# Edge messages of a graph kernel split into a float32r part and its rest, and summed by float32r matmuls

## The edit

The Relu is written as a float32r tile (`part` 0) in two halves of two steps each; VectorE makes the rest, max(product, 0) minus the float32r part, also as float32r (`part` 1), from the products in PSUM. Each product with the one-hot rows, now float32r too, becomes two, one for each part, summed in PSUM. In VectorE's order the column adds of group n-4 come first, then the rests of group n-3, then the one-hot rows of group n-2. The rows of column and tile numbers, held whole for the length of the program before, are loaded by each pass for its own groups; and the feature loads of the first 7 groups are issued between the table loads of the pass's start (before: those of the first 2).

```diff
@@ -166,8 +166,6 @@
         edge_w4 = sb("edge_w4", [P, DIM])
-        wcol_row = sb("wcol_row", [1, SLOTS], I32)
-        tile_row = sb("tile_row", [1, SLOTS], I32)
@@ -384,11 +382,9 @@
-                sp.dma_start(wcol_row[:], wcol_dram.rearrange("j p -> (j p)").unsqueeze(0)).then_inc(s_back, 16)
-                sp.dma_start(tile_row[:], tile_dram.rearrange("j p -> (j p)").unsqueeze(0)).then_inc(s_back, 16)
@@ -1083,11 +1079,13 @@
             EDGE_GROUPS = len(groups)
             if groups:
                 attr_ring = sb(f"attr_ring{layer}", [P, 2, SUPER], F32, tail)
-                onehot = sb(f"onehot{layer}", [P, 2, 2 * GROUP, EWIN], F32, tail)
-                edge_msg = sb(f"edge_msg{layer}", [P, GROUP, 2, DIM], F32, tail)
+                onehot = sb(f"onehot{layer}", [P, 2, 2 * GROUP, EWIN], F32R, tail)
+                edge_msg = sb(f"edge_msg{layer}", [P, 2, GROUP, 2, DIM], F32R, tail)
+                wcol_row = sb(f"wcol_row{layer}", [1, EDGE_GROUPS * GROUP], I32, tail)
+                tile_row = sb(f"tile_row{layer}", [1, EDGE_GROUPS * GROUP], I32, tail)
                 s_attr = [sem(f"s_attr{h}_{layer}") for h in range(2)]
-                s_ones, s_prod, s_msg, s_hot, s_sums, s_adds = sems(
-                    *(f"edge_{n}{layer}" for n in ("ones", "prod", "msg", "hot", "sums", "adds")))
+                s_ones, s_prod, s_msg, s_rest, s_hot, s_sums, s_adds, s_cells = sems(
+                    *(f"edge_{n}{layer}" for n in ("ones", "prod", "msg", "rest", "hot", "sums", "adds", "cells")))
             pieces = [slice(k, k + SPLIT) for k in range(0, SRCS, SPLIT)]
             NP = len(pieces)
             CHUNKS_HERE = GROUPS * NP
@@ -1101,6 +1099,12 @@
                 g, k = divmod(n, NP)
                 src = raw[:, g % 2].rearrange("p (u s n) -> p s u n", u=GWIN, s=SRCS)[:, pieces[k]]
                 return ring[:, n % CRING].rearrange("p s (u n) -> p s u n", u=GWIN), src
+
+            def message(part, half):
+                return edge_msg[:, part, 2 * half:2 * half + 2].rearrange("p r c d -> p r (c d)")
+
+            def products(half):
+                return banks[:, 2 + 2 * half:4 + 2 * half, 0:2 * DIM]
 
             with nc.Block() as block:
                 @block.sync
@@ -1120,9 +1124,10 @@
                     def load_features(e):
                         if e == 0:
                             sp.wait_ge(s_ones, 1)
+                            sp.wait_ge(s_cells, 32)
                         if e >= 2:
                             sp.wait_ge(s_prod, e - 1)
-                        at = groups[e] * GROUP
+                        at = e * GROUP
                         sp.reg_load(tile_regs, tile_row[0:1, at:at + GROUP])
                         for r in range(GROUP):
                             tile = sp.snap(tile_regs[r], min_val=0, max_val=TILES - 1)
@@ -1131,6 +1136,11 @@
 
                     with sp.If(is_sorted(sp) > 0):
                         tile_regs = [sp.alloc_register(f"tile{layer}_{k}") for k in range(GROUP)]
+                        if groups:
+                            cells = slice(groups[0] * GROUP, (groups[-1] + 1) * GROUP)
+                            for row, cells_of in ((wcol_row, wcol_dram), (tile_row, tile_dram)):
+                                sp.dma_start(row[:], cells_of.rearrange("j p -> (j p)")[cells].unsqueeze(0))\
+                                    .then_inc(s_cells, 16)
                         for k in range(NP):
                             if k >= TBUFS:
                                 sp.wait_ge(s_low, k - TBUFS + 1)
@@ -1141,10 +1151,10 @@
                             load_table(k)
                             if k < 2:
                                 load_raw(k)
-                                if groups:
-                                    load_features(k)
+                            if groups:
+                                load_features(k)
                         for n in range(CHUNKS_HERE):
-                            if 2 <= n < EDGE_GROUPS:
+                            if NP <= n < EDGE_GROUPS:
                                 load_features(n)
                             if n % NP == NP - 2 and n // NP + 2 < GROUPS:
                                 load_raw(n // NP + 2)
@@ -1163,8 +1173,8 @@
 
 
                                 act.wait_ge(s_prod, e + 1)
-                                nc.scalar.activation(edge_msg[:].rearrange("p r c d -> p r (c d)"),
-                                                     banks[:, 2:6, 0:2 * DIM], ACT.Relu).then_inc(s_msg, 1)
+                                for h in range(2):
+                                    nc.scalar.activation(message(0, h), products(h), ACT.Relu).then_inc(s_msg, 1)
                             if n < CHUNKS_HERE:
                                 act.wait_ge(s_raw[g % 2], 16 * (g // 2 + 1))
                                 if n >= CRING:
@@ -1193,7 +1203,9 @@
                             .broadcast_to([P, 2 * GROUP, EWIN]), ALU.is_equal).then_inc(s_hot, 1)
 
                     def add_sums(e):
-                        at = groups[e] * GROUP
+                        at = e * GROUP
+                        if e == 0:
+                            dve.wait_ge(s_cells, 32)
                         dve.reg_load(col_regs, wcol_row[0:1, at:at + GROUP])
                         dve.wait_ge(s_sums, e + 1)
                         for r in range(GROUP):
@@ -1203,6 +1215,12 @@
                                 dve.wait_ge(s_adds, e * GROUP + r)
                             v.tensor_tensor(part, part, bank[6 + e % 2][:, r * EWIN:(r + 1) * EWIN],
                                             ALU.add).then_inc(s_adds, 1)
+
+                    def low_parts(e):
+                        for h in range(2):
+                            dve.wait_ge(s_msg, 2 * e + h + 1)
+                            v.scalar_tensor_tensor(message(1, h), products(h), 0.0, message(0, h), ALU.max,
+                                                   ALU.subtract).then_inc(s_rest, 1)
 
                     with dve.If(is_sorted(dve) > 0):
                         if groups:
@@ -1219,10 +1237,12 @@
                                                 ALU.subtract).then_inc(s_low, 1)
                             if g and k == 4 and g <= GROUPS - 1:
                                 add_group(g - 1)
+                            if 0 <= n - 4 < EDGE_GROUPS:
+                                add_sums(n - 4)
+                            if 0 <= n - 3 < EDGE_GROUPS:
+                                low_parts(n - 3)
                             if 0 <= n - 2 < EDGE_GROUPS:
                                 make_onehot(n - 2)
-                            if 0 <= n - 4 < EDGE_GROUPS:
-                                add_sums(n - 4)
                         if layer == 0:
 
 
@@ -1263,15 +1283,16 @@
                         last.then_inc(s_prod, 1)
 
                     def sum_messages(e):
-                        pe.wait_ge(s_msg, e + 1)
                         pe.wait_ge(s_hot, e + 1)
+                        pe.wait_ge(s_rest, 2 * e + 2)
                         if e >= 2:
                             pe.wait_ge(s_adds, (e - 1) * GROUP)
                         for r in range(GROUP):
                             for c in range(2):
-                                last = nc.tensor.matmul(bank[6 + e % 2][:, r * EWIN:(r + 1) * EWIN],
-                                                        edge_msg[:, r, c, :], onehot[:, e % 2, 2 * r + c, :],
-                                                        start=(c == 0), stop=(c == 1))
+                                for part in range(2):
+                                    last = nc.tensor.matmul(bank[6 + e % 2][:, r * EWIN:(r + 1) * EWIN],
+                                                            edge_msg[:, part, r, c, :], onehot[:, e % 2, 2 * r + c, :],
+                                                            start=(c == part == 0), stop=(c == part == 1))
                         last.then_inc(s_sums, 1)
 
                     with pe.If(is_sorted(pe) > 0):
@@ -1284,7 +1305,7 @@
                         if layer == 0:
                             pe.wait_ge(s_found, 1)
                             if EDGE_GROUPS:
-                                pe.wait_ge(s_msg, EDGE_GROUPS)
+                                pe.wait_ge(s_rest, 2 * EDGE_GROUPS)
                             nc.tensor.matmul(bank[2][0:1, 0:1], col[:, 0:1], ones[:, 0:1], start=True,
                                              stop=True).then_inc(s_total, 1)
             tail.close()
```

More of the change, by code:

```diff
@@ L386, in _ @@
                 sp.wait_ge(s_back, 80)
-                sp.dma_start(wcol_row[:], wcol_dram.rearrange("j p -> (j p)").unsqueeze(0)).then_inc(s_back, 16)
-                sp.dma_start(tile_row[:], tile_dram.rearrange("j p -> (j p)").unsqueeze(0)).then_inc(s_back, 16)
                 sp.dma_start(unit_row[:], unit_dram.rearrange("j p -> (j p)").unsqueeze(0)).then_inc(s_back, 16)
```

(2 more changed lines are left out.)

## The computation

```python
e = jax.nn.relu(_bn(edge_attr @ ee_w1 + ee_b1, ee_g1, ee_bb1)) @ ee_w2 + ee_b2
agg_edge = jax.ops.segment_sum(e, dst, num_segments=N)
h = h + agg_edge
neigh = jax.ops.segment_sum(h[src], dst, num_segments=N)
```

## Baseline

| | us |
|---|---|
| median of 3 runs (lowest, highest) | 3117.32 (3114.38, 3124.91) |
| profiled execution | 3120.74 |
| its span | 3119.0 |

### One profiled run, no edit

One profiled execution on the slowest core, in us unless ns is written; L12 is line 12 of the kernel. 1 busy time (PEld: TensorE's weight loads), 2 busy tenths in 40 slices (PEclk: granted clock), 3 DMA queues, 4 the chain that ended last, 5 costly groups with the idle time before them and its releaser, 6 DMA issues. The chain is left out here.

```text
span 3119.0 us, 51498 instructions
## 1 busy us (share of the span) xinstructions
PE 2204.7 (71%) x15623; PEld 1873.4 (60%) x15625; DVE 1507.0 (48%) x4417; ACT 1739.4 (56%) x1656; POOL 175.4 (6%) x101
## 2 busy tenths in 40 slices
PE   3832266566655655799999992799999950499971
PEld 1421144444433333699999992699999940499951
DVE  5975499998888777233333335233333255100001
ACT  0001114567878878566666651566666730399971
POOL 1584000000000000000000000000000010000000
PEclk9975599999988878799999996799999985799995
DMA  3321100011111111422222301422222211433302
GB/s 107 132 71 53 54 10 26 38 44 51 51 57 57 51 57 57 144 74 103 75 74 74 104 12 37 145 77 101 74 74 85 90 42 41 142 149 149 135 15 82
DMA packets 134249, 234.92 MB, mean 75 GB/s; under 512 B 24300, under 2 KB 109907, under 8 KB 127539
## 3 DMA queue, kind: packets, MB, share of 16 engines
q1 hardware_dynamic: 126420, 222.69, 20.4%
q0 software_dynamic: 7648, 9.87, 1.1%
HBM read 177.13 MB, written 55.26 MB: 75 GB/s over the span
## 5 line engine op out<-in xcount | busy, mean ns | idle before, releaser
L1250 PE MATMUL bank<-ring,parts 128*128 128x368 f32 x4998 | 905.8, 337 | 92.6 <-ACT ring L1177 75.9
L1250 PEld LDWEIGHTS bank<-ring,parts 128*128 128x128 f32 x4998 | 836.3, 190 | 121.3 <-issue 95.1
L1006 PE MATMUL bank<-hot_key,hot_low 128*128 128x392 bf16 x2352 | 528.1, 375 | 343.2 <-ACT bank L959 251.2
L1006 PEld LDWEIGHTS bank<-hot_key,hot_low 128*128 128x128 bf16 x2352 | 334.9, 148 | 536.6 <-issue 510.6
L1025 DVE TENSOR_SCALAR hot_key<-key_iota,key_steps 128x392 bf16<-128x392 bf16 x2352 | 569.2, 316 | 0.0
L1177 ACT ACTIVATE ring<-raw 128x2576 fp32r<-128x2576 uint8 x238 | 554.2, 2350 | 10.8 <-DMA raw<-counts 9.6
L957 ACT ACTIVATE staged<-bank 128x784 uint8<-128x784 f32 x391 | 321.6, 822 | 309.8 <-PE bank L1006 309.5
L1190 DVE TENSOR_TENSOR onehot<-node_iota,dst_steps 128x512 f32<-128x512 f32 x220 | 152.3, 692 | 613.9 <-PE bank L1272 613.9
L1272 PEld LDWEIGHTS bank<-onehot,edge_msg 128*128 128x128 f32 x3520 | 426.0, 193 | 8.8 <-ACT edge_msg L1166 8.8
L1272 PE MATMUL bank<-onehot,edge_msg 128*128 128x64 f32 x3520 | 420.3, 273 | 8.2 <-ACT edge_msg L1166 8.2
L1166 ACT ACTIVATE edge_msg<-bank 128x1024 f32<-128x1024 f32 x220 | 225.7, 1026 | 357.0 <-PE bank L1260 357.0
(11 more groups left out here) (206 smaller groups left out, 1110.1 us busy)
## 6 DMA issues: line engine op xcount, KB each, us to landing
raw<-counts SPq DMA_DIRECT2D x51, 2254.0 KB, 8.2
counts<-staged SPq DMA_DIRECT2D x97, 392.0 KB
attr_ring<-in_attr_tiles SPq DMA_DIRECT2D x880, 16.0 KB, 1.7
feat<-in_edge_attr SPq DMA_DIRECT2D x20, 625.0 KB
table<-nodes SPq DMA_DIRECT2D x3, 3125.0 KB
table_sb<-table SPq DMA_DIRECT2D x18, 448.0 KB, 6.5
nodes<-in_x SPq DMA_DIRECT2D x1, 3125.0 KB
x_rows<-in_x SPq DMA_DIRECT2D x1, 3125.0 KB
```

Source lines behind the costliest of these rows:

```text
L1006: last = nc.tensor.matmul(flat_banks[:, bass.ds(at, BLOCK)], hot_low[:, h, :, k], hot_key[:, h, k, :], start=False, stop=False, skip_group ...
L1250: last = nc.tensor.matmul(bank[g % 2][:, 0:GCOLS], parts[:, k * SPLIT + s, part, :], ring[:, n % CRING, s, :], start=(k == s == part == 0) ...
```

## Measured

Change in run time: +2.4%.

| | before, us | after, us |
|---|---|---|
| median (lowest, highest) | 3116.6 (3114.4, 3124.9), 4 runs | 3192.7 (3190.1, 3195.6), 4 runs |
| span of the profiled execution | 3119.0 | 3188.3 |

The kernel is slower: ratio 1.024, 95% interval 1.0218 to 1.0261. In seven runs beside the experiments the kernel before had the same median, 3116.6 us (3114.2 to 3124.7). I had forecast 3128 us with 3160 us as the upper end.

The account below looks back on a forecast made before the run. The prediction took TensorE to bound the interleaved periods, with message sums bound by weight loads and unchanged. It added 11 us for wider matmul spacing to 3117 us, forecasting 3128 us, range 2918 to 3160.

Parts of the forecast that it names:

- steady period: In the 220 chunk-plus-edge-group periods of 4.9 us: TensorE bounds, weight loads set the sums' pace, and their 1.82 us stay.
- small loads of column and tile numbers: At each pass start: these loads cost 1 or 2 us, given back where they are left out.
- extra 11 us on TensorE: In the message sums: float32r matmuls come 3 ns further apart, on 3520 matmuls 11 us.
- just fits: In each period: work from products to rest, about 2.2 us, finishes behind the chunk's 2.42 us.
- chain of 2.2 us: From feature products through ScalarE's half activations to VectorE's rest: about 2.2 us, hidden behind the chunk's 2.42 us.
- strongest way to a faster kernel: In the message sums: float32r loads hide or shrink, matmuls start 58 ns apart, 197 us go, 2920 us; faster overall 0.34.
- opposite danger: In the message sums: 10 ns more per matmul, giving 3152 us; slower overall had chance 0.38.

## Afterwards

### Why the prediction was wrong

**The main cause.** The kernel became slower because the feature loads of the first seven groups were put between the table loads of a pass's start, in one in-order DMA queue. Each feature load waits until an earlier group's products have freed its buffer; the table load behind it waits too, although its own buffer is free; and the Relu and the rests of waiting messages stand behind that table's copy and part in the orders of ScalarE and VectorE. The first eight chunks went from 48.8 and 50.1 us to 83.9 and 84.2 us in the two passes, together 69.2 us; the profiled spans differ by 69.3 us, and the smaller differences elsewhere cancel. With the loads back in their old order and all the rest of the change in place, the kernel took 3136.4 us instead of 3192.7; with that order alone put into the kernel before, it took 3171.9 us instead of 3116.6. So 55 or 56 of the 76 us come from that order; it also lets the rests lengthen each stalled turn, as the order alone gave starts of 75 us and the whole change 84.

**The step that failed.** The prediction followed the steady period and named for the pass's start only the small loads of column and tile numbers, at 1 or 2 us. It mentioned neither the moved feature loads nor the wait on `s_prod` that they carry into the queue, though both stood in the diff. Its sum, 3117 us + 11 us, had no term for a start drawn out by the queue, which measured +69 us with the rests behind it.

**The steady period, right.** The prediction said that float32r leaves the message sums as long as they were: 16 weight loads of 128 x 128 a group before and after, and the loads set the pace, not the 64 columns. Measured: 16 sums took 1.82 us before and 1.80 us after, and the period stayed at 4.9 us. Two measurements bear it out: half the columns left the sums at 1.78 us, and two bf16 parts in place of two float32r parts took the distance between matmuls from 112 to 30 ns. The bf16 run changed the one-hot rows too, so that the gain is all the weights' is likely and not shown. The Trainium skill, "TensorE: Matmul & The Clock Gate", section "LDWEIGHTS (loading the stationary operand)", has a load of P columns take P / 1.2 ns, 107 ns for 128. The distance between matmuls, 112 ns for float32 and float32r, is 5% above that; the profile gives a single load 193 ns. The same page's section "Weight-path perf modes — Fast Weight Load (FWL) and DoubleRow" says that fast weight load is on for 128 weights and a type that is not FP32, with a gain of about 2 and no win for fp32. Here float32r tiles gained nothing over float32; a bf16 load lasted 99 ns instead of 193, which agrees with that gain, while the matmuls came 3.7 times closer together.

**The extra 11 us on TensorE, wrong.** The prediction added 3 ns to each of 3520 matmuls since float32r chunk matmuls are further apart than their columns need. The sums became 0.02 us shorter a group, not longer. This term alone put the forecast above the old time, so that the kernel did become slower is luck and does not speak for the prediction.

**ScalarE and VectorE, right in the period, wrong at its edges.** Two half activations of 0.595 us and two rests of 0.682 us did fit behind the chunk. But "just fits" was true of the common period only. In some periods VectorE is late (L1216 are the adds, L1222 the rests):

```profile
1357.43 2.60 PE L1270 MATMUL bank<-ring,parts 128*128 128x368 f32 x14
1357.57 1.09 ACT L1177 ACTIVATE edge_msg<-bank 128x512 fp32r<-128x512 f32 x2 [1.50 <-PE bank L1280]
1357.80 0.95 DVE L1216 TENSOR_TENSOR acc<-acc,bank 128x64 f32 x3 [0.50 <-DVE acc L1216]
...
1358.66 1.28 DVE L1222 SCALAR_TENSOR_TENSOR edge_msg<-bank,edge_msg 128x512 fp32r<-128x512 f32 x2
...
1360.05 1.94 PE L1293 MATMUL bank<-onehot,edge_msg 128*128 128x64 f32 x16
...
1362.58 4.17 PE L1270 MATMUL bank<-ring,parts 128*128 128x368 f32 x14
```

The adds paused 0.50 us, the rests came later, the sums began 2.62 us after their chunk instead of 2.44, and the following chunk ran partly at the lower clock: 4.01 us (1362.58 to 1366.59). From the eighth chunk of a pass on, nine periods were lengthened to 5.14 to 5.16 us, and four of these were followed by one of about 6.45 us: some 8 us in all. As the common period is slightly shorter than before, the later stretches of the two passes grew by only 1.5 and 3.7 us. What makes the adds pause was not tried. The kernel before has such pauses of 0.34 to 0.5 us among its adds too, 15 of them, mostly nine groups apart, and none of its later periods is longer than 4.95 us: there the adds come last in VectorE's order. After the change they are mostly eight groups apart, and the rests wait behind them. The prediction's chain of 2.2 us behind a chunk of 2.42 us left hardly any room for that. With the loads in their old order 20 us of the 76 stay. The trace of that kernel shows 8 us of them in the starts, whose cause was not taken apart, and 5 us in the stretches with such periods; of the others, 2.7 us before the first chunk are of the size by which that stretch varied from trace to trace, so no cause is settled for them, and 4 us are the distance of the profiled execution before from its median.

**The rivals named.** The prediction's strongest way to a faster kernel was float32r loads that shrink, for 2920 us. They did not shrink; the bf16 kernel, at 2964.7 us, shows what cheaper loads were worth. Its opposite danger was 10 ns more per matmul, for 3152 us; the distance stayed at 112 ns, so that did not happen either. Neither rival was about the pass's start.

### What to carry to other kernels

When a load is moved inside an in-order queue, write down what it waits for and what stands behind it; a load whose buffer is freed by the pipeline's own progress does not belong ahead of loads that the same progress needs. Cost the start of a pass by itself, apart from the steady period, whenever the order of its loads changes. And where small matmuls are bound by their weight loads, as these seem to be, replacing one float32 product by two float32r ones gains nothing: here neither the type float32r nor half the columns shortened the sums, and bf16 did.

### What the runs showed of the hardware that was not expected

- With weights of 128 x 128 and 64 columns, float32r matmuls are as far apart as float32 ones (112 ns both, 16 of them in 1.80 and 1.82 us); with bf16 operands the same matmuls are 30 ns apart, and a load lasts 99 ns instead of 193.
- Streaming fewer columns made the kernel slower. With 32 instead of 64 columns in the message sums TensorE stayed busy without a gap, its matmuls were no closer together, and the granted clock of 1500 to 1700 us was 0.85 where it had been 1.00; the whole run took 3265 us (one run) against 3136 us.
- A delay of about 0.2 us ahead of the sums was followed in four of nine cases by a stretch at the lower clock level, costing about 1.5 us each (periods of 6.45 us among those of 4.91).
- VectorE's adds pause for 0.34 to 0.5 us at regular distances, mostly nine groups before and eight after the change; why is open.
